# Moving the stores of finished rows from SyncE's queue to ScalarE's, in seven of eight batches of a graph attention layer

## The chip, the cores and the metric

One core of one Trainium2 chip runs the whole kernel. The metric is device time in microseconds (us) of one execution; lower is better.

## What is computed

The layer takes x (8 batches of 2048 rows by 512, float32), an adjacency matrix of 2048 by 2048 per batch (int32), a weight W (512 by 512) and a vector a of 1024 numbers:

```python
Wh = matmul(x, W)
s_i = Wh @ a[:512];  s_j = Wh @ a[512:]
e = leaky(s_i[:, :, None] + s_j[:, None, :])        # slope 0.2
e = where(adj > 0, e, -9e15)
attention = softmax(e, axis=1)                      # over the rows i
h = einsum('bij,bjf->bif', attention, Wh)
out = layernorm(x + leaky(h), axis=-1)              # mean and variance over the 512, eps 1e-5
```

## The kernel before, in words

Each batch is cut into 16 tiles of 128 rows. All five engines run one software pipeline whose unit is the step: `run(eng, step)` calls `step(b, l)` on every engine for the batches 0 to 6 with l from 4 to 19, and for the last batch with l from 4 to 11. l is counted from the start of batch b, so that l = 16 to 19 are the first four steps of the next batch's attention product, in which batch b is finished at the same time. Ahead of the loop stands an order written out call by call for the first steps of batch 0; behind it stands the end of the last batch. The order within a step is the order of the calls in each engine's own `step`.

What one step does on each engine:

- **TensorE** makes the product in `rows(mb, ml, k)`, k from 0 to 3. Each call adds 12 matmuls (four tiles of j, each as high by high, high by low and low by high halves in float16) into the PSUM bank `main[k]`. Behind k = 1 it runs `project` for the tile that lies four steps ahead: 12 more matmuls of the transposed x (`xt`) with W, line 728. A step is thus 60 matmuls.
- **ScalarE** (`act`): `split_prob` (`prob_hi`, L544), `exponential` (L528, L532), `split_x` (L569, high half of x for the tile that lies five steps ahead), `rectify` (L521), `keep_first` (L575; only in l = 16 to 19 and 0 to 3: the first copy of a bank into the row accumulator `acc`), `split_value` (`val_hi`, L550), `scale_rows` (L582, leaky of finished rows), `normalise` (L589, layer norm of finished rows) and the third `keep_first`.
- **VectorE**: `mask_score` (L933), `low_prob` (L943), `cast_mask` (L972), `low_x` (L987, low half of x), `low_value` (L955), `add_rows` (L1000), `moments` (L1007, L1012), and in l = 4 to 8 `sum_tile` (L862) for the row sums of the next batch.
- **GpSimd**: in l = 13 to 18, adds the residual (L450) and works out the reciprocal standard deviations of three tiles (L456 to L462).
- **SyncE** (`sp`) issues every DMA of the kernel, all in one queue, in the order of its `step`: `turn_mask` (two transposes of the mask), `load_adj`, `load_x`, `load_stat` or `load_resid` (x rows into `x_ring`), **`store`**, and last `turn_x` (L366, the transpose of `x_parts` into `xt`, for the tile that lies five steps ahead, the one that `project` takes a step later).

The rows are finished in six parts: `ENDS` is (0, 1), (2, 3, 4), (5, 6, 7), (8, 9, 10), (11, 12, 13), (14, 15), and `ends(b, l, after)` gives part e in step l = 12 + e + after. Part e is scaled in l = 12 + e, has its residual added and its moments taken in l = 13 + e, and is normalised and stored in l = 14 + e. So the stores 0 to 5 of a batch lie in l = 14 to 19. In step l, `turn_x` is for tile l + 5 of the batch, that is, in l = 14 to 19 for tiles 3 to 8 of the next batch.

Semaphores around the change: `norm_done` counts normalised tiles (ScalarE to SyncE), `stored[e]` counts landed stores of part e. `keep_first` of row tile `it` of the next batch writes `acc[:, it, :]` and so waits for the `stored` of the part that holds `it`:

```python
wait(act, main_done, b, IT * STEPS, it + 1)
wait(act, stored[next(e for e, ts in enumerate(ENDS) if it in ts)], b, 16, 0)
```

In l = 18 store 4 (tiles 11 to 13) is followed at the start of the next step by `keep_first` of tile 11; in l = 19 store 5 (tiles 14, 15) is followed at once, in the same step, by `keep_first` of tile 14. `turn_x` waits for `xlo_done` (VectorE's low half of x) and `proj_done`, and stands in SyncE's queue behind `store`, which waits for `norm_done`.

Of the kernel before, what the change touches and what calls it, by code (L numbers as in the profile page):

```python
# [5 lines left out]
def graph_attention_resnorm(nc, x, adj, w, a, out):  # L6
# [8 lines left out]
    STEPS = N // P  # L15
# [16 lines left out]
    ENDS = [(0, 1), (2, 3, 4), (5, 6, 7), (8, 9, 10), (11, 12, 13), (14, 15)]  # L32
# [13 lines left out]
    out_rows = out.rearrange("b (t p) d -> b p t d", p=P)  # L46
# [7 lines left out]
    with ctx:  # L54
        def sb(name, shape, dt=f32):
            return ctx.enter_context(nc.sbuf_tensor(name, shape, dt))
# [4 lines left out]
        def sem(name):  # L61
            return ctx.enter_context(nc.semaphore(name))
# [9 lines left out]
        acc = sb("acc", [P, STEPS, D])  # L72
# [68 lines left out]
        stored = [sem(f"stored{k}") for k in range(len(ENDS))]  # L141
# [34 lines left out]
        hleaky_done = sem("hleaky_done")  # L176
# [8 lines left out]
        norm_done = sem("norm_done")  # L185
# [17 lines left out]
        def lead(eng, *sems):  # L203
            for s in sems:
                eng.sem_inc(s, LEAD[s.name])

        def wait(eng, s, b, per_batch, count):

            v = b * per_batch + count + (LEAD.get(s.name, 0) if per_batch else 0)
            if v > 0:  # L210
                eng.wait_ge(s, v)

        def real(b, l, ahead):

            return 0 <= STEPS * b + l + ahead < STEPS * B
# [10 lines left out]
        def place(b, l):  # L226

            return b + l // STEPS, l % STEPS

        def x_tiles(b, l):  # L230

            return [place(b, l + SCORE)] if real(b, l, SCORE) else []
# [5 lines left out]
        def follows(b):  # L238

            return 0 <= b < B - 1  # L240

        def ends(b, l, after):

            e = l - END0 - after
            assert not (b == B - 1 and e >= 0)
            return e if 0 <= e < len(ENDS) else None
# [1 line left out]

        @block.sync
        def _(sp):  # L250
            lead(sp, *stored)
            for t in range(XT):
                sp.sem_inc(x_in[t % 2], 16)
            for k in range(MT):
# [6 lines left out]
            def load_stat(b, t):  # L261


                if t < RING:
                    if b > 1:
                        wait(sp, resid_done, b - 1, STEPS, 0)
                    else:
                        wait(sp, sums_vec, 1, 2 * STEPS, 0)
                        wait(sp, sums_act, 1, STEPS, 0)
                else:  # L270
                    wait(sp, sums_vec, b, 2 * STEPS, 2 * (t - RING + 1))
                    wait(sp, sums_act, b, STEPS, t - RING + 1)
                sp.dma_start(x_ring[:, t % RING, :], x_rows[b, t, :, :]).then_inc(xstat_in[t % RING], 16)
# [12 lines left out]
            def turn_mask(pb_, pt):  # L286

                if early(pb_, pt):
                    return
                r, h = pt // PAIR, pt % PAIR  # L290
                wait(sp, cast_done, pb_, CS * STEPS, CS * (pt + 1))
                for j in range(PAIR):
                    t = PAIR * r + j
                    wait(sp, score_done, pb_, STEPS, t - MT + 1)
                    sp.dma_start_transpose(
                        mask_t[:, t % MT, h * IH * P:(h + 1) * IH * P].rearrange("p (i q) -> p i q", q=P),
                        mask[:, pt % 2, j, :, :].rearrange("p i q -> p (i q)"),
                    ).then_inc(turned_in[t % MT][h], 16)

            def load_adj(pb_, pt):  # L300

                for c in range(CS):
                    k = CS * pt + c
                    r, ck = pt // PAIR, CS * (pt % PAIR) + c
                    wait(sp, cast_done, pb_, CS * STEPS, k - RING + 1)
                    sp.dma_start(
                        adj_sb[:, k % RING, :, :],
                        adj_rows[pb_, :, CR * ck:CR * ck + CR, r * PAIR * P:(r + 1) * PAIR * P],
                    ).then_inc(adj_in[k % RING], 16)

            def load_x(pb_, pt):

                wait(sp, xlo_done, pb_, STEPS, pt - 1)
                sp.dma_start(x_sb[:, pt % 2, :], x_rows[pb_, pt, :, :]).then_inc(x_in[pt % 2], 16)

            def write_row(b):


                wait(sp, row_turned, b - 1, 1, 1)
                wait(sp, row_in, b - 1, 16, 0)  # L320
                for q in range(P // SQ):
                    sp.dma_start(row.rearrange("(t q p) -> q t p", q=P // SQ, p=SQ)[q, 0:COLS, :],
                                 turned_columns[SQ * q:SQ * q + COLS, :]).then_inc(row_out, 16)

            def read_row(b):

                wait(sp, row_out, b - 1, 16 * (P // SQ), 16 * (P // SQ))
                wait(sp, rect_done, b - 1, STEPS, 0)
                wait(sp, max_read, b - 1, 1, 0)
                sp.dma_start(spread_row[:, b % 2, :],  # L330
                             row[0:COLS * P].rearrange("(o n) -> o n", o=1).to_broadcast([P, COLS * P])).then_inc(row_in, 16)

            def step(b, l):
                if real(b, l, CAST - 1):
                    turn_mask(*place(b, l + CAST - 1))
                if l == ROW_OUT and follows(b):
                    write_row(b + 1)
                if real(b, l, CAST + 1):
                    load_adj(*place(b, l + CAST + 1))
                if l == ROW_OUT and follows(b):  # L340
                    read_row(b + 1)
                if real(b, l, TURN):
                    load_x(*place(b, l + TURN))
                if follows(b):

                    for t in SUMS.get(l + 1, ()):
                        load_stat(b + 1, t)
                if l == LAST - 1 and follows(b + 1):

                    for t in SUMS[FIRST]:  # L350
                        load_stat(b + 2, t)
                e = ends(b, l, 0)
                if e is not None:
                    for t in ENDS[e]:
                        load_resid(b, t)
                e = ends(b, l, 2)
                if e is not None:
                    store(b, e)
                for x_tile in x_tiles(b, l):
                    turn_x(*x_tile)  # L360

            def turn_x(pb_, pt):
# [4 lines left out]
                    xt[:, pt % 2, :, :].rearrange("p s (k q) -> p (s k) q", q=P),  # L367
                    x_parts[:, pt % 2, :, :].rearrange("p s d -> p (s d)"),
                ).then_inc(xt_in[pt % 2], 16)

            def store(b, e):

                t, n = ENDS[e][0], len(ENDS[e])
                wait(sp, norm_done, b, STEPS, t + n)
                sp.dma_start(out_rows[b, :, t:t + n, :], acc[:, t:t + n, :]).then_inc(stored[e], 16)

            for k in range(GROUPS):
                target = early_hi[:, GT * (k + 1):GT * (k + 2), :] if k < GROUPS - 1 else x_ring[:, :, :]
# [38 lines left out]
            for t in range(STEPS + RING):  # L417
                if t < STEPS:
                    load_resid(B - 1, t)
                if t >= RING and t % 2:  # L420

                    n = t - RING - 1
# [52 lines left out]

        @block.scalar
        def _(act):
            lead(act, hleaky_done, norm_done)

            def take_wa(s):  # L480

# [103 lines left out]
            def normalise(b, e):  # L585

                wait(act, rstd_done, b, len(ENDS), e + 1)
                for k, t in enumerate(ENDS[e]):
                    nc.scalar.activation(acc[:, t, :], acc[:, t, :], ACT.Identity, bias=offset[:, e % 2, k:k + 1],  # L589
                                         scale=rstd[:, e % 2, k:k + 1]).then_inc(norm_done, 1)  # L590

            def step(b, l):
                def rows(l, k):

                    mb, ml = place(b, l)
                    if real(b, l, 0) and ml < GT:
                        keep_first(mb, IT * ml + k)

                if real(b, l, SPLIT):
                    split_prob(*place(b, l + SPLIT))  # L600
                rows(l - 1, IT - 1)
                if real(b, l, SCORE):
                    exponential(*place(b, l + SCORE))
                    for x_tile in x_tiles(b, l):
                        split_x(*x_tile)
                if real(b, l, RECT):
                    rectify(*place(b, l + RECT))
                rows(l, 0)
                if follows(b):
                    for t in SUMS.get(l, ()):  # L610
                        sum_tile(b + 1, t)
                rows(l, 1)
                if real(b, l, SPLIT):
                    split_value(*place(b, l + SPLIT))
                e = ends(b, l, 0)
                if e is not None:
                    for t in ENDS[e]:
                        scale_rows(b, t)
                e = ends(b, l, 2)
                if e is not None:  # L620
                    normalise(b, e)
                rows(l, 2)


# [72 lines left out]
            for t in range(STEPS + 2):  # L697
                if t < STEPS:
                    scale_rows(B - 1, t)
                if t >= 2:  # L700

                    n = t - 2
# [502 lines left out]
```

## Time and profile before

| | us |
|---|---|
| median of three runs (lowest to highest) | 1727.43 (1724.88 to 1731.44) |
| the profiled execution, its own time | 1730.69 |
| its span, first to last instruction | 1728.9 |
| TensorE busy | 1681.5 (97% of the span) |
| VectorE busy | 1491.3 (86%) |
| ScalarE busy | 1246.2 (72%) |
| GpSimd busy | 398.6 (23%) |
| mean granted TensorE clock | 0.992 |

Times in rows are counted from the first instruction of the span. "DVE" is VectorE, "ACT" ScalarE, "POOL" GpSimd, "PE" TensorE, and "SPq" a DMA instruction in SyncE's queue, with the time that its issue took and not the transfer's. A number in square brackets behind a row is the idle time of that engine ahead of the instruction, and what ended it. An instruction that the profile shows for 0.38 us on PE starts 0.22 us behind the one before it, since matmuls overlap.

### The profile page before, as it was taken

What the parts mean: (1) busy time and instruction counts of PE and PEld (TensorE: products, weight loads), DVE (VectorE), ACT (ScalarE), POOL (GpSimd) and SP (SyncE); (2) the same over time, 40 slices, a digit from 0 to 9 for tenths busy, and PEclk for the clock granted to TensorE, in tenths of its full rate; (3) what the DMA queues carried; (4) which work ended last, traced back from release to release, by engine and by line L of the source; (5) the groups of instructions that cost most, each with busy time, mean ns of one, the idle gap of its engine ahead of it and who ended that gap; (6) DMA issues with size and microseconds to landing.
All of it is one profiled execution on the core that took longest, in us unless ns stands there. A gap on an engine that the chain in (4) does not pass through costs nothing. (4 is left out here: it accounts for less than half of the span.)

```text
span 1728.9 us, 23805 instructions
## 1 busy us (share of the span) xinstructions
PE 1681.5 (97%) x7796; PEld 766.1 (44%) x7796; DVE 1491.3 (86%) x2302; ACT 1246.2 (72%) x1552; POOL 398.6 (23%) x321
## 2 busy tenths in 40 slices
PE   4999999999999999999999999999999999999998
PEld 3444444444444444444444444444444444444443
DVE  8889889798987989889796997979979798896748
ACT  7887579766797667966688765886669775797524
POOL 0000047100470005600065001740027200371002
PEclk7999999999999999999999999999999999999999
DMA  9998869878799797998879888798978988798315
GB/s 278 212 254 218 221 181 269 230 205 227 206 261 248 192 228 210 274 226 199 226 217 262 231 199 223 215 267 216 222 197 251 242 223 206 197 261 225 91 37 171
DMA packets 606164, 376.74 MB, mean 218 GB/s; under 512 B 408536, under 2 KB 539608, under 8 KB 605144
## 3 DMA queue, kind: packets, MB, share of 16 engines
q1 hardware_dynamic: 606040, 375.22, 82.3%
q8 instruction: 62, 1.02, 0.3%
q14 instruction: 62, 0.51, 0.1%
HBM read 242.94 MB, written 33.62 MB: 160 GB/s over the span
## 5 line engine op out<-in xcount | busy, mean ns | idle before, releaser
L759 PE MATMUL main<-val_hi,prob_hi 128*128 128x512 f16 x2032 | 770.1, 379 | 0.6 <-DVE val_lo L955 0.6
L761 PE MATMUL main<-val_hi,prob_lo 128*128 128x512 f16 x2032 | 770.1, 379 | 0.0
L760 PE MATMUL main<-val_lo,prob_hi 128*128 128x512 f16 x2032 | 770.1, 379 | 0.0
L450 POOL TENSOR_TENSOR acc<-acc,x_ring 128x512 f32<-128x512 f32 x112 | 177.2, 1607 | 959.2 <-ACT acc L582 959.2
L728 PE MATMUL proj<-w_hi,xt 128*128 128x512 f16 x1024 | 327.3, 381 | 17.0 <-DMA xt<-x_parts 11.1
L943 DVE TENSOR_TENSOR prob_lo<-score,prob_hi 128x2048 f16<-128x2048 f32 x124 | 283.6, 2287 | 55.9 <-ACT prob_hi L544 55.9
L1000 DVE TENSOR_TENSOR acc<-main,acc 128x512 f32<-128x512 f32 x384 | 261.9, 682 | 51.8 <-PE main L761 48.8
L759 PEld LDWEIGHTS main<-val_hi,prob_hi 128*128 128x128 f16 x2032 | 198.8, 98 | 241.3 <-issue 2.0
L761 PEld LDWEIGHTS main<-val_hi,prob_lo 128*128 128x128 f16 x2032 | 198.8, 98 | 239.9
L760 PEld LDWEIGHTS main<-val_lo,prob_hi 128*128 128x128 f16 x2032 | 198.8, 98 | 239.3
L933 DVE CUSTOM_DVE_ANT_0 score<-mask_t,score 128x2048 f32<-128x2048 bf16 x124 | 286.4, 2310 | 0.0
L544 ACT ACTIVATE prob_hi<-score 128x2048 f16<-128x2048 f32 x124 | 235.8, 1902 | 54.5 <-PE main L761 54.4
L532 ACT ACTIVATE score<-score,negm 128x2048 f32<-128x2048 f32 x124 | 248.3, 2003 | 4.1
L521 ACT ACTIVATE score<-spread_row,s 128x2048 f32<-128x2048 f32 x124 | 246.5, 1989 | 0.0
L972 DVE TENSOR_SCALAR mask<-adj_sb 128x1024 bf16<-128x1024 int32 x248 | 205.1, 828 | 4.0 <-DMA adj_sb<-in_adj 4.0
L528 ACT ACTIVATE negm<-peak 128x1 f32<-128x1 f32 x128 | 25.7, 201 | 240.1 <-DVE peak L933 240.1
L728 PE MATMUL proj<-w_lo,xt 128*128 128x512 f16 x512 | 195.1, 381 | 0.0
L955 DVE SCALAR_TENSOR_TENSOR val_lo<-proj,inv,val_hi 128x512 f16<-128x512 f32 x128 | 95.6, 747 | 84.0 <-ACT val_hi L550 83.8
L728 PEld LDWEIGHTS proj<-w_hi,xt 128*128 128x128 f16 x1024 | 100.6, 98 | 145.3 <-DMA xt<-x_parts 21.6
L550 ACT ACTIVATE val_hi<-proj,inv 128x512 f16<-128x512 f32 x128 | 86.9, 679 | 96.4 <-PE proj L728 96.3
L456 POOL TENSOR_SCALAR vareps<-mv 128x3 f32<-128x3 f32 (+1 forms) x42 | 91.9, 2187 | 209.7 <-DVE mv L1012 199.2
L987 DVE SCALAR_TENSOR_TENSOR x_parts<-x_sb,small,x_parts 128x512 f16<-128x512 f32 x123 | 120.0, 976 | 23.0 <-ACT x_parts L569 23.0
(91 smaller groups left out, 1106.8 us busy)
## 6 DMA issues: line engine op xcount, KB each, us to landing
adj_sb<-in_adj SPq DMA_DIRECT2D x256, 512.0 KB, 4.7
x_ring<-in_x SPq DMA_DIRECT2D x240, 256.0 KB, 5.1
x_sb<-in_x SPq DMA_DIRECT2D x123, 256.0 KB, 5.3
out_y<-acc SPq DMA_DIRECT2D x28, 768.0 KB, 4.0
out_y<-acc SPq DMA_DIRECT2D x21, 512.0 KB, 3.1
spread_row<-row SPq DMA_DIRECT2D x7, 1088.0 KB, 9.2
mask_t<-mask SPq DMA_TRANSPOSE x248, 3.3
prob_hi<-in_x SPq DMA_DIRECT2D x3, 1024.0 KB, 10.0
```

The lines of the kernel that those rows point to most:

```text
L450: nc.gpsimd.tensor_tensor(acc[:, t, :], acc[:, t, :], x_ring[:, t % RING, :], ALU.add).then_inc(resid_done, 1)
L521: nc.scalar.activation(score_of(b, t), si[:, b % 2, :], ACT.Prelu, bias=s2[:, b % 2, t:t + 1], alpha=ALPHA).then_inc(rect_done, 1)
L532: nc.scalar.activation(score_of(pb_, pt), score_of(pb_, pt), ACT.Exp, bias=negm[:, q:q + 1], accum_out=colsum[:, q:q + 1]).then_inc(exp_do ...
L544: nc.scalar.activation(prob_hi[:, pt % (2 * GT), :], score_of(pb_, pt), ACT.Copy).then_inc(phi_done, 1)
L728: last = nc.tensor.matmul(proj[:, :], xt[:, pt % 2, side, k * P:(k + 1) * P], r_[:, k, :], start=(k == 0 and n == 0), stop=(k == KT - 1 an ...
L759: nc.tensor.matmul(main[k][:, :], ph, val_hi[:, first + j, :], start=(j == 0), stop=False)
L760: nc.tensor.matmul(main[k][:, :], ph, val_lo[:, first + j, :], start=False, stop=False)
L761: last = nc.tensor.matmul(main[k][:, :], pl, val_hi[:, first + j, :], start=False, stop=(j == GT - 1))
L933: nc.vector.tensor_tensor_reduce(out=score_of(pb_, pt), in0=flipped, in1=score_of(pb_, pt), scale=1.0, scalar=-3.0e38, op0=ALU.add, op1=AL ...
L943: nc.vector.tensor_tensor(prob_lo[:, pt % (2 * GT), :], score_of(pb_, pt), prob_hi[:, pt % (2 * GT), :], ALU.subtract).then_inc(plo_done, 1)
L972: nc.vector.tensor_scalar(target.rearrange("p j i q -> p i j q"), adj_sb[:, k % RING, :, :].rearrange("p i (j q) -> p i j q", q=P), 0.0, M ...
L1000: nc.vector.tensor_tensor(acc[:, it, :], main[k][:, :], acc[:, it, :], ALU.add).then_inc(freed_vec, 1)
```

## The change

SyncE's `step` loses `store`; ScalarE's `step` calls the same `store` behind `normalise`, with its wait and its DMA on ScalarE's queue. The last batch's stores, behind the loop, stay with SyncE. The initial count of the `stored` semaphores is set by ScalarE in place of SyncE.

```diff
@@ -248,7 +248,6 @@
         @block.sync
         def _(sp):
-            lead(sp, *stored)
...
-                e = ends(b, l, 2)
-                if e is not None:
-                    store(b, e)
                 for x_tile in x_tiles(b, l):
                     turn_x(*x_tile)
...
-            def store(b, e):
-
-                t, n = ENDS[e][0], len(ENDS[e])
-                wait(sp, norm_done, b, STEPS, t + n)
-                sp.dma_start(out_rows[b, :, t:t + n, :], acc[:, t:t + n, :]).then_inc(stored[e], 16)
...
         @block.scalar
         def _(act):
-            lead(act, hleaky_done, norm_done)
+            lead(act, hleaky_done, norm_done, *stored)
...
+            def store(b, e):
+
+                t, n = ENDS[e][0], len(ENDS[e])
+                wait(act, norm_done, b, STEPS, t + n)
+                act.dma_start(out_rows[b, :, t:t + n, :], acc[:, t:t + n, :]).then_inc(stored[e], 16)
...
                 e = ends(b, l, 2)
                 if e is not None:
                     normalise(b, e)
+                    store(b, e)
                 rows(l, 2)
```

## Rows read from the trace of the kernel before

**Rows 1.** The page, busy time by engine.
```profile
PE 1681.5 (97%) x7796; PEld 766.1 (44%) x7796; DVE 1491.3 (86%) x2302; ACT 1246.2 (72%) x1552; POOL 398.6 (23%) x321
```

**Rows 2.** Who waited for whom, TensorE: total us, times, longest us.
```profile
PE proj L728 <- DMA xt<-x_parts: 11.1, 13, 2.1
```

**Rows 3.** Seven batch ends, 36 us each: stretch, length, busy time by engine, clock, DMA.
```profile
265.00:301.00 36.00, 34.93 (x163) 15.70 (x162) 32.03 (x41) 33.61 (x43) 28.04 (x20) 1.00 0.93 260
...
1522.00:1558.00 36.00, 35.40 (x165) 15.87 (x164) 32.25 (x43) 33.98 (x44) 28.04 (x20) 1.00 0.94 261
sum 252.00, PE 246.76 PEld 110.39 DVE 225.16 ACT 237.62 POOL 196.31; mean PE 35.25 PEld 15.77 DVE 32.16 ACT 33.95 POOL 28.05
```

**Rows 4.** Who waited for whom, SyncE's queue: total us, times, longest us.
```profile
SPq L375 <- ACT acc L589: 157.5, 42, 4.7
```

**Rows 5.** Timeline of SyncE's queue at store 2 of the first batch.
```profile
279.00 0.39 SPq L375 DMA_DIRECT2D out_y<-acc  x1
279.49 2.00 SPq L366 DMA_TRANSPOSE xt<-x_parts  x1
```

**Rows 6.** Timeline of VectorE: the low half of the x tile that is turned there.
```profile
271.96 1.76 DVE L987 SCALAR_TENSOR_TENSOR x_parts<-x_sb,small,x_parts 128x512 f16<-128x512 f32 x1
```

**Rows 7.** Timeline of TensorE a moment later.
```profile
283.26 0.38 PE L761 MATMUL main<-val_hi,prob_lo 128*128 128x512 f16 x1
284.71 0.39 PE L728 MATMUL proj<-w_hi,xt 128*128 128x512 f16 x1 [1.07 <-DMA xt<-x_parts]
```

**Rows 8.** Timeline of ScalarE at the first batch's end, and one row of the third's.
```profile
255.05 0.20 ACT L528 ACTIVATE negm<-peak 128x1 f32<-128x1 f32 x1 [1.84 <-DVE peak L933]
...
265.61 1.91 ACT L544 ACTIVATE prob_hi<-score 128x2048 f16<-128x2048 f32 x1 [0.55 <-PE main L761]
...
276.75 2.22 ACT L589 ACTIVATE acc<-acc,offset,rstd 128x512 f32<-128x512 f32 x3
278.87 0.58 ACT L575 ACTIVATE acc<-main 128x512 f32<-128x512 f32 x1
...
300.52 0.69 ACT L550 ACTIVATE val_hi<-proj,inv 128x512 f16<-128x512 f32 x1 [0.47 <-PE proj L728]
...
307.36 0.60 ACT L575 ACTIVATE acc<-main 128x512 f32<-128x512 f32 x1 [1.76 <-DMA out_y<-acc]
...
313.54 0.68 ACT L550 ACTIVATE val_hi<-proj,inv 128x512 f16<-128x512 f32 x1
...
320.76 0.60 ACT L575 ACTIVATE acc<-main 128x512 f32<-128x512 f32 x1 [5.14 <-DMA out_y<-acc]
...
718.44 0.69 ACT L550 ACTIVATE val_hi<-proj,inv 128x512 f16<-128x512 f32 x1 [0.26 <-PE proj L728]
```

**Rows 9.** Landing of line 375: first batch's stores 4 and 5, then all 42.
```profile
DMA to landing us min/median/max: 3.9/3.9/3.9
...
DMA to landing us min/median/max: 5.0/5.0/5.0
...
DMA to landing us min/median/max: 3.0/3.9/5.6
```

**Rows 10.** VectorE in two stretches behind store 5: stretch, length, busy, clock, DMA.
```profile
312.00:327.00 15.00, 7.00 (x8) 1.00 1.07 282
327.00:379.60 52.60, 52.60 (x98) 1.00 0.84 219
```

**Rows 11.** Six mid-batches, 48 us each, columns as in rows 3.
```profile
367.00:415.00 48.00, 47.28 (x219) 21.15 (x218) 46.67 (x82) 32.54 (x42) 0.00 (x0) 1.00 0.82 214
...
sum 288.00, PE 281.52 PEld 126.31 DVE 276.24 ACT 191.46 POOL 0.00; mean PE 46.92 PEld 21.05 DVE 46.04 ACT 31.91 POOL 0.00
```

**Rows 12.** Timeline of TensorE in the first of them, tile 14.
```profile
402.31 0.39 PE L728 MATMUL proj<-w_hi,xt 128*128 128x512 f16 x1 [0.72 <-DMA xt<-x_parts]
```

**Rows 13.** Issue of line 366, SyncE's transposes of x: ns min, median, max.
```profile
L366 SPq DMA_TRANSPOSE xt<-x_parts x128: 1231/1247/3461, 32.9 to 1657.4; - x128
```

**Rows 14.** The same part of the last batch, columns as in rows 3.
```profile
1623.00:1671.00 48.00, 48.00 (x225) 21.77 (x223) 30.14 (x35) 21.78 (x21) 0.00 (x0) 1.00 0.23 56
```

## The prediction

> **What bounds the kernel now.** I read the page's busy times first: PE is busy 1681.5 us of a span of 1728.9 [rows 1], so at most 47 us could be had, and most of that lies in the start. The waits of TensorE come next: in the steady part it waits for one thing alone, the transposed x tile of `project`, 11.1 us in 13 waits [rows 2]. The stretches show where. Seven windows of 36 us, one at each batch end where stores 2 and 3 lie, hold 252 - 246.76 = 5.2 us of PE idle [rows 3]. Six windows of 48 us in the middle of the batches 1 to 6, around tiles 12 to 15, hold 288 - 281.52 = 6.5 us [rows 11]. Elsewhere between them PE runs without a gap. A visible gap understates its cost, since a matmul shown for 0.38 us holds PE for 0.22: the gap of 1.07 us has starts 1.45 us apart [rows 7], so it costs 1.23. With 0.16 us more for each of some 11 gaps, the batch ends lose about 7.0 us, and the middles, with 8 gaps, 7.8.
>
> The queue of SyncE tells why. The low half of the x tile is done at 271.96 + 1.76 = 273.7 [rows 6], yet its transpose is issued at 279.5, right behind store 2 at 279.0 [rows 5]. That store waited for ScalarE's normalisation, which ends at 276.75 + 2.22 = 278.97 [rows 8]. SyncE spends 157.5 us so, in 42 waits [rows 4]. The transpose lands as PE runs dry at 284.7 [rows 7].
>
> **What the change takes away.** With the store gone from SyncE, `turn_x` of tile 5 goes out at about 273.8, 5.7 us earlier, and every gap at the batch ends is covered even if its landing takes 3 us more. That is worth up to 7.0 us, 1.0 per batch. Nothing else is behind the store in SyncE's queue but this and the next step's mask transposes and loads; they go out earlier too, and their waits for free slots hold them as before.
>
> **Whether the gain stays.** Look at what follows. Behind store 5 `keep_first` of tile 14 waits for its landing, 5.14 us to 320.76, and `prob_hi`, `exponential` and `split_x` queue behind it [rows 8]. VectorE has only 7.0 us of work in the 15 us to 327.0, and from there to 379.6 it is busy for 52.60 of 52.60 us [rows 10]: four steps without a pause, at its own pace and not at PE's, with their start set by that landing. The transposes of tiles 9 to 13, and the long one for tile 14 after them, hang on this run of VectorE. PE waits at tile 14 again [rows 12]. So where PE gets there a microsecond earlier, it waits there a microsecond longer. In batches 1 to 6 the gain at the batch end is given back at tile 14 but for the spare left there in the trace (some 0.3 us in one batch, next to nothing in the others). What counts in those six is how far the chain normalise, store, landing, `keep_first`, VectorE's run moves. Only in the last batch, with no row sums to make and PE at 48.00 of 48.00 [rows 14], does the gain of 0.8 us stay.
>
> **The chain, term by term.** (a) *ScalarE's issue.* No DMA of ScalarE is in the trace. The nearest row is SyncE's store: 0.39 us, and the next instruction 0.10 behind it [rows 5]. ScalarE's instructions overlap by 0.10 (278.97 against 278.87 [rows 8]), which a wait for its own last write gives up. So c = 0.6 us per store. The lower end is 0.1, were the issue to run beside the engine. The upper end is 0.6 + 1.25, were it to wait for one of SyncE's transposes to be issued [rows 13]. I take 0.6, the like instruction's price.
> Stores 0 and 1 lie ahead of ScalarE waits of 1.84 and 0.55 us [rows 8], which cover them; if these were gone they would cost as much as the others. Stores 2 and 3 lie where ScalarE has no idle time, and push everything behind them. Stores 4 and 5 cost nothing on ScalarE, because it waits for their landing anyway. So 6 batches x 2 x 0.6 = 7.2 us. Against it stands the time in which ScalarE waits for PE at `val_hi` in l = 18: 0.47 us in the first batch, 0.26 in the third [rows 8], 2.8 over the six as I read the same place in each. PE comes earlier now, so this wait goes. Term (a): +4.4.
> (b) *Landing of store 4.* It moves alone today, since SyncE stands still until it is issued, and lands in 3.9 us [rows 9]. Now SyncE runs ahead, and its mask transposes, 1 MB of adjacency and 768 KB of x are being moved at that moment. Two-tile stores land in 3.0 us at best and 5.6 at worst [rows 9], so company costs 0 to 2.6. I take +1.0, nearer the lower end, as the whole store is short beside its latency. ScalarE's idle wait of 1.76 [rows 8] grows by it, and `val_hi` at 313.54, which has no idle ahead of it, moves. Six times 1.0: +6.0.
> (c) *Landing of store 5.* Today it stands in the queue behind three x loads: 5.0 us in the first batch and 5.6, the longest of all, in the sixth [rows 9], 4.5 in the mean of the six. In its own queue it need not wait for them, but shares with the adjacency loads. Bounds 3.0 and 5.6; I take 3.9, the median of all [rows 9]. Six times -0.6: -3.6.
> (d) Spare at tile 14: -0.35. The last batch: -0.8.
> Sum: 4.4 + 6.0 - 3.6 - 0.35 - 0.8 = +5.7 us. From the profiled execution's 1730.7 that gives 1736.4; from the median of the runs, 3.3 lower, 1733.1. I forecast **1733**, 0.3% above before. Half a per cent, 8.6 us, is about what a measurement of this kernel can tell from no change, so this counts as the same.
>
> The trace has one DMA queue, in which a store waits its turn behind x loads: 5.0 us against 3.0 [rows 9]. By the Trainium skill (DMA: Bandwidth & Descriptors, Queues, rings and completion order) each DMA engine takes turns between its queues by packets, so a second queue shares rather than waits. Terms (b) and (c) would then both be right in sign; with one shared order (c) would be 0 and the sum +9.3.
>
> **Rivals.**
> 1. *The issue itself is dear* (the other side, slower). After the change SyncE issues its mask transposes and adjacency loads just when ScalarE comes to stores 2 and 3: today they stand behind the store and `turn_x`, and they move ahead with it. If ScalarE's issue has to wait for SyncE's, c grows by anything to 1.25 us [rows 13]. For it: each step has two mask transposes and two loads. Against it: nothing in the trace shows two issuers, as there is one. At 0.8 more, 12 stores add 9.6: +15.3, 1743. It decides from c = 0.85 on. The Trainium skill speaks for this one (Perfetto Trace Analysis, DMA Instruction HWDGE): the block that makes descriptors is shared and locked for one sequencer at a time. No row here can show it.
> 2. *Company of the stores costs 2.6 us each time* [rows 9], on both landings: 1.6 x 6 = +9.6 on (b) and 1.7 x 6 = +10.2 on (c): 1753 if both are hit, 1743 if only store 4 is.
> 3. *The chain has slack that I don't see,* or lands earlier: ScalarE's issue is nearly free (c = 0.1) and store 4 lands as before. Then (a) is -1.6, (b) 0, and the sum is -6.3: 1721. If in addition the mid-batch gaps shrink with an earlier store 5, up to 1715. For it: the gaps at the batch ends go for certain. Against it: VectorE's run without a gap [rows 10] and PE's wait behind it [rows 12].
> 4. *Nothing moves:* SyncE's transpose of x held by something else. Against it: [rows 5, 6], 5.7 us apart with only the store between. 1727.
>
> **How the numbers follow.** The forecast's mechanism with c between 0.4 and 0.8 has 0.45, rival 1 0.25, rival 2 0.08, rival 3 0.18, rival 4 0.04. The range runs from 1720, rival 3, to 1746, over rival 1 and half of rival 2; for the forecast alone it is 1727 to 1740. Faster by over 0.5% (under 1718.8) needs the far end of rival 3: 0.10. Slower by over 0.5% (above 1736.1) holds rivals 1 and 2 and the upper part of the forecast: 0.38. Within it: 0.52.
>
> **What would show it.** Right: PE idle of nearly nothing in the seven windows [rows 3], and more than 6.5 us in the six [rows 11] (7.8 now with the hidden part; the sum says 7.8 + 6.2 given back + 6.5 added, about 20). SyncE's wait for L589 gone, `turn_x` issued right behind L987. ScalarE's row behind stores 2 and 3 starts 0.6 us after the normalisation ends; the wait for the landing of store 4 is near 2.8 us and that of store 5 near 4.5. Wrong: if the mid-batch windows show no more idle than before, the chain is not rigid, and the time falls by about 7 us. If ScalarE's gap at a store is over 0.85 us, rival 1 holds. If PE waits for anything but `xt`, I have missed a consumer.

## The result

The changed kernel takes 1741.41 us in the median of six runs (1739.69 to 1742.94), the kernel before 1727.63 beside it (six runs): ratio 1.0072, 95% interval 1.0058 to 1.0086. That is 12 to 14 us slower, and beyond the half per cent. The profiled execution spans 1741.1 us against 1728.9. The batch ends gained exactly what was forecast, and the middles lost more than that.

### The profile page after: what moved, and what is told of

Read it like the earlier page. It is cut to its first block and busy times, and to the rows that moved or that the text cites. A ratio compares the mean times of both kernels' runs of the same rounds, so it can differ in the third digit from the quotient of the medians.

```text
span 1741.1 us, 23805 instructions
## 1 busy us (share of the span) xinstructions
PE 1684.7 (97%) x7796; PEld 765.9 (44%) x7796; DVE 1501.2 (86%) x2302; ACT 1248.1 (72%) x1552; POOL 392.7 (23%) x321
## 5 line engine op out<-in xcount | busy, mean ns | idle before, releaser
L440 POOL TENSOR_TENSOR acc<-acc,x_ring 128x512 f32<-128x512 f32 x112 | 188.8, 1710 | 974.3 <-ACT acc L572 974.3
L969 DVE TENSOR_SCALAR mask<-adj_sb 128x1024 bf16<-128x1024 int32 x248 | 212.7, 859 | 4.8 <-DMA adj_sb<-in_adj 4.8
L984 DVE SCALAR_TENSOR_TENSOR x_parts<-x_sb,small,x_parts 128x512 f16<-128x512 f32 x123 | 123.5, 1005 | 27.4 <-ACT x_parts L559 27.4
```

Of the source, the lines that this page charges most:

```text
L440: nc.gpsimd.tensor_tensor(acc[:, t, :], acc[:, t, :], x_ring[:, t % RING, :], ALU.add).then_inc(resid_done, 1)
L969: nc.vector.tensor_scalar(target.rearrange("p j i q -> p i j q"), adj_sb[:, k % RING, :, :].rearrange("p i (j q) -> p i j q", q=P), 0.0, M ...
```

## The profile after

SyncE's queue comes first. The transpose of tile 5 no longer goes out behind the store. Here is the row of VectorE that makes its input:

```profile
272.53 1.76 DVE L984 SCALAR_TENSOR_TENSOR x_parts<-x_sb,small,x_parts 128x512 f16<-128x512 f32 x1
```

Who waited for whom, SyncE's queue (total us, times, longest), and its timeline below:

```profile
SPq L362 <- DVE x_parts L984: 272.7, 67, 9.6
```

```profile
275.87 1.23 SPq L362 DMA_TRANSPOSE xt<-x_parts  x1
277.20 2.66 SPq L294 DMA_TRANSPOSE mask_t<-mask  x2
```

The row of 157.5 us for normalisation [rows 4] has no successor. The transpose starts 1.6 us behind its input in this step and not 5.8 [rows 5, 6]; in the steps around it follows at once. The next lines show PE in the seven windows of the batch ends, and then in six windows of 90 us in the middles, both in the columns of [rows 3]. The windows of 90 us reach from tile 9 to tile 15, since PE now waits at more places; cut over the same tiles, the kernel before shows the 6.5 us of [rows 11] and no more:

```profile
sum 252.00, PE 252.00 PEld 114.19 DVE 237.23 ACT 229.83 POOL 189.15; mean PE 36.00 PEld 16.31 DVE 33.89 ACT 32.83 POOL 27.02
```

```profile
328.00:418.00 90.00, 87.19 (x403) 38.98 (x401) 88.37 (x160) 62.23 (x83) 0.00 (x0) 1.00 0.82 211
...
sum 540.00, PE 519.30 PEld 231.25 DVE 525.76 ACT 370.56 POOL 0.00; mean PE 86.55 PEld 38.54 DVE 87.63 ACT 61.76 POOL 0.00
```

No idle is left at the batch ends, against 5.2 us [rows 3]. In the middles PE is idle for 540 - 519.3 = 20.7 us. Counted from start to start of `project`, which also takes in what the overlap of the matmuls hides, the ends went from 7.0 to 0.0 and the middles from 7.8 to 26.5: +11.7, and that is the difference of the spans but for 0.6 us in the start.

TensorE's waits tell who waits at those places. They show a consumer that the prediction had not named, `main` behind `val_lo` at l = 8, which is made in the same run of VectorE:

```profile
PE proj L725 <- DMA xt<-x_parts: 12.8, 14, 2.3
PE main L709 <- DVE wacol L848: 9.8, 2, 9.5
PE main L756 <- DVE val_lo L952: 7.5, 6, 1.5
```

Now to the chain. This is ScalarE's timeline at the first batch's end, to be laid beside [rows 8]; "ACTq" is a DMA in its queue:

```profile
277.32 2.22 ACT L579 ACTIVATE acc<-acc,offset,rstd 128x512 f32<-128x512 f32 x3
279.57 0.38 ACTq L586 DMA_DIRECT2D out_y<-acc  x1
280.05 0.60 ACT L565 ACTIVATE acc<-main 128x512 f32<-128x512 f32 x1 [0.51 <-ACT acc L579]
...
301.56 0.68 ACT L540 ACTIVATE val_hi<-proj,inv 128x512 f16<-128x512 f32 x1
...
304.38 0.44 ACTq L586 DMA_DIRECT2D out_y<-acc  x1
...
309.72 0.60 ACT L565 ACTIVATE acc<-main 128x512 f32<-128x512 f32 x1 [2.41 <-DMA out_y<-acc]
...
315.90 0.68 ACT L540 ACTIVATE val_hi<-proj,inv 128x512 f16<-128x512 f32 x1
...
322.37 0.60 ACT L565 ACTIVATE acc<-main 128x512 f32<-128x512 f32 x1 [4.38 <-DMA out_y<-acc]
```

The issue takes 0.38 us, the engine stands for 0.51, and with the 0.10 of overlap that is lost the store costs 0.61. `val_hi` at 301.56 has no idle time ahead of it any more, where there were 0.47. The landings of line 586 are, for store 4 and store 5 of the first batch and for all 42:

```profile
DMA to landing us min/median/max: 5.3/5.3/5.3
...
DMA to landing us min/median/max: 4.3/4.3/4.3
...
DMA to landing us min/median/max: 3.5/5.3/7.2
```

Before, they were 3.9, 5.0 and a median of 3.9 [rows 9]. VectorE in the two stretches behind store 5 works as before [rows 10], only later, and PE, which was full then, has 2.2 us of idle in the second (columns as in [rows 3]):

```profile
314.00:328.50 14.50, 14.50 (x68) 6.57 (x67) 7.26 (x9) 10.09 (x14) 0.00 (x0) 1.00 0.76 203
328.50:381.00 52.50, 50.29 (x232) 22.40 (x231) 52.50 (x97) 37.11 (x53) 0.00 (x0) 1.00 0.80 206
```

Read at the same places in each of the six batches and measured from PE's `project` of tile 3, whose time no engine but PE sets, the chain moved so (us, sum over six batches against the kernel before; the table is worked out from the starts of the instructions, for the experiments too). Each of the first four columns is a stretch of the chain that begins where the one before it ends, and the last column, the start of VectorE's run, is their sum:

```
                                   issue of   to keep_first  to issue   to keep_first  VectorE's x_parts
                                   store 4    of tile 11     of store 5 of tile 14     of tile 9
the change                          +4.0        +8.4           0.0        -1.9           +10.5
e1  turn_x first, stores on SyncE   -3.8        +1.4           0.0        -3.7            -6.1
e2  SyncE held at store 4           +3.9        -0.2           0.0       +25.2           +28.9
e5  SyncE held at stores 4 and 5    +4.0        -0.2           0.0        -4.6            -0.8
e6  ScalarE delayed, before         +3.1        -0.7           0.0        +0.5            +2.8
e9  ScalarE issues 4 and 5          +0.4       +12.7           0.0        -2.3           +10.8
e10 ScalarE issues 0 to 3           +4.2        -0.6           0.0        -1.9            +1.6
```

## Experiments

Theory A is that of the prediction: six batches are timed by the chain from the normalisation over the landings of stores 4 and 5 to VectorE's run, and the change lengthens that chain by ScalarE's issues and by company on the DMA engines. Its rivals are that the loss is ScalarE's issue time alone (C), or that it comes from the second queue, or from SyncE running ahead, and ScalarE's time is hidden (B, D).

### Halves of the change

**e10: stores 0 to 3 with ScalarE, 4 and 5 with SyncE; e9: the reverse.**

```diff
                     normalise(b, e)
-                    store(b, e)
+                    if e in (0, 1, 2, 3):        # e9: (4, 5)
+                        store(b, e)
...
+                e = ends(b, l, 2)                # SyncE, ahead of turn_x
+                if e in (4, 5):                  # e9: (0, 1, 2, 3)
+                    t, n = ENDS[e][0], len(ENDS[e])
+                    wait(sp, norm_done, b, STEPS, t + n)
+                    sp.dma_start(out_rows[b, :, t:t + n, :], acc[:, t:t + n, :]).then_inc(stored[e], 16)
```

> The other half: ScalarE issues stores 0 to 3, SyncE the stores 4 and 5 ahead of turn_x as before. Theory A: the batch ends' 7.0 us go, ScalarE's issue time moves the chain by 4.0 us over six batches, the landings of stores 4 and 5 are as before: 4.0 - 0.35 - 0.8 = +2.9 us, ratio to before 1.0017. If the landings account for nothing and the issues for all: 1.007.

> Half of the change: ScalarE issues stores 4 and 5 only; stores 0 to 3 stay with SyncE ahead of turn_x. ScalarE issues nothing where it is full; the batch ends keep most of their 7 us of PE idle, since turn_x of tiles 3 to 6 stands behind stores 0 to 3 as before. Theory A: store 4 lands 1.4 us later than before (SyncE's loads are in flight beside it), store 5 0.3 earlier: +6.5 us on the chain of six batches, ratio to before 1.0035 to 1.004. Rival C (the loss is ScalarE's issue time at stores 2 and 3): 1.000.

Measured: e10 1.0006 (0.9994 to 1.0017), e9 1.0062 (1.0045 to 1.0079). The two add up to 1.0068, and the change is 1.0072. e10 has most of what was wanted (the batch ends' idle falls from 7.0 to 1.8 us) and all of ScalarE's issues where ScalarE is full (+4.2 on the chain), and it ends as no change. Its middles, windows of 90 us as above, and the landings of its stores 4 and 5, which SyncE issues (14 of them):

```profile
sum 540.00, PE 528.73 PEld 237.68 DVE 524.92 ACT 367.62 POOL 0.00; mean PE 88.12 PEld 39.61 DVE 87.49 ACT 61.27 POOL 0.00
```

```profile
DMA to landing us min/median/max: 3.6/3.9/5.3
```

Counted from start to start, these middles lose 13.4 us against 7.8, 5.6 more, though VectorE's run moved by only 1.6. The rest is what PE gained at the ends of the first six batches, 4.5 us, and gave back: theory A says 4.5 + 1.6 less the spare. So the giving back is seen here with the landings of stores 4 and 5 near what they were.

e9 issues nothing where ScalarE is full and has nearly the whole loss, so rival C falls. Its loss is larger than the 1.0035 to 1.004 that were expected, since store 4 landed later than forecast. The stores that ScalarE issues in e9, KB each and median us to landing, stand here below those that SyncE issues:

```profile
out_y<-acc SPq DMA_DIRECT2D x21, 768.0 KB, 4.0
out_y<-acc SPq DMA_DIRECT2D x14, 512.0 KB, 3.1
out_y<-acc ACTq DMA_DIRECT2D x7, 768.0 KB, 6.2
out_y<-acc ACTq DMA_DIRECT2D x7, 512.0 KB, 4.3
```

### Is it the company, or the queue?

**e2: the changed kernel, SyncE held at store 4; e5: at stores 4 and 5.** ScalarE still issues.

```diff
+                e = ends(b, l, 2)
+                if e in (4, 5):                  # e2: e == 4
+                    wait(sp, norm_done, b, STEPS, ENDS[e][-1] + 1)
                 for x_tile in x_tiles(b, l):
                     turn_x(*x_tile)
```

> The changed kernel, but SyncE stands still ahead of turn_x in l = 18 until part 4 is normalised, as it did before the change; ScalarE still issues all stores. Theory A: store 4 has the DMA engines to itself again and lands in 3.9 us in place of 5.3, so ScalarE's keep_first of tile 11 comes 1.4 us earlier in six batches: -8 us against the changed kernel, ratio to before about 1.0025. Rival C (the loss is ScalarE's issue time and nothing else): no difference from the changed kernel, ratio 1.007.

Measured: 1.0155 (1.014 to 1.017), 14 us slower than the changed kernel, where 8 faster were expected. Half of theory A is in it all the same: store 4 lands in 4.0 us in the first batch and in the five others. But SyncE, now behind with its transposes and loads, meets store 5 with them. Landing of stores 4 and 5 in the first batch, and of all 42:

```profile
DMA to landing us min/median/max: 4.0/4.0/4.0
...
DMA to landing us min/median/max: 8.2/8.2/8.2
...
DMA to landing us min/median/max: 3.5/5.4/11.1
```

Store 5 took 6.6 to 11.1 us in the six batches. This is what the -0.2 and +25.2 of the table stand for. The wait moved the collision, it didn't remove it.

> The changed kernel, but SyncE stands still ahead of turn_x in l = 18 and l = 19 until part 4 or 5 is normalised, so that both stores have the DMA engines to themselves for their first microseconds. Standing still at store 4 alone brought its landing to 4.0 us and pushed SyncE's backlog onto store 5, which landed in 6.6 to 11.2. Theory A (the landings are lengthened by what SyncE has in flight in its own queue, and PE's middles follow them): both land in about 4 us, only ScalarE's issue time is left (4.0 us over six batches, less 1.2 at the batch ends): ratio to before 1.001, at most 1.004; 10 to 13 us faster than the changed kernel. Rival C (a store on ScalarE's queue is slower in itself, whatever stands beside it): store 5 stays above 6 us and the ratio above 1.010.

Measured: 1.0009 (1.0001 to 1.0018). With SyncE held at both, both land fast (store 4 in 4.0 us in all six batches), so a store on ScalarE's queue is not slower in itself, which is what this expectation calls rival C. Store 5 of the first batch:

```profile
DMA to landing us min/median/max: 3.6/3.6/3.6
```

So of the change's loss next to nothing is left, though ScalarE's issue time (+4.0) is still paid; store 5, which landed 4.6 us sooner over the six batches than in the kernel before, makes up for it. The two stores aren't without company even so: by the packets of the trace, SyncE's queue moved 0.3 to 0.7 MB of loads beside store 5 in each of the six, and it landed in 3.2 to 4.6 us. So ScalarE's issue time alone is not the loss, here a second time.

### ScalarE's time alone

**e6: the kernel before, with one unread copy of 0.58 us on ScalarE behind parts 2 and 3.** The copy is added work and computes nothing of the layer.

```diff
                     normalise(b, e)
+                    if e in (2, 3):
+                        nc.scalar.activation(idle_out[:, e - 2, :], w_hi[:, 0, :], ACT.Copy)
```

> The kernel before (all stores with SyncE), with one ScalarE copy of 512 columns that nobody reads, 0.58 us, behind the normalisation of parts 2 and 3: ScalarE's issue time alone, without a second DMA queue. Added work, not part of the computation. Theory A: 12 x 0.58 - 2.8 (ScalarE's wait for PE in l = 18) = +4.2 us, ratio 1.0024, shown as store 4 being issued 0.4 to 0.9 us later after PE's tile 3 in six batches. Rival D (ScalarE's time is hidden, the whole loss was the queue): 1.000. If nothing absorbs it: 14 x 0.58 = 8.1 us, 1.0047.

Measured: 1.0013 (1.0003 to 1.0023). That is just under the 1.0024 that was expected. Store 4 is issued 3.1 us later over six batches, where 4.2 were expected. So the term is real, it is near the size that its row gave, and it is small.

**e3: the changed kernel with one more small DMA behind stores 2 and 3.**

```diff
                     store(b, e)
+                    if e in (2, 3):
+                        act.dma_start(scrap[2 * b + e - 2], half[:, 0:1]).then_inc(scrapped, 16)
```

> The changed kernel with one more DMA issued by ScalarE behind each of the stores 2 and 3: 512 bytes to a scratch tensor, which nobody waits for. Theory A: each costs ScalarE about 0.45 us where it has no idle time, 12 of them count (the last batch's are free): +5.4 us against the changed kernel, ratio to before 1.010. Theory B (the loss comes from the DMA queues, ScalarE's time is hidden): no difference, 1.007.

Measured: 1.0343 (1.0325 to 1.0362), +47 us against the changed kernel where 5.4 or nothing was expected. It doesn't answer its question, because the small DMA is not small. Its line in the issues (KB each, median us to landing), and three stretches of the first batch end (last two columns: DMA share, GB/s):

```profile
scrap<-half ACTq DMA_DIRECT2D x14, 0.5 KB, 11.5
```

```profile
296.00:298.00 2.00, 2.00 (x11) 0.91 (x10) 2.00 (x1) 1.97 (x3) 2.00 (x2) 1.00 1.21 332
298.00:305.00 7.00, 7.00 (x35) 3.14 (x33) 6.35 (x11) 6.83 (x10) 2.32 (x1) 1.00 0.95 56
305.00:312.00 7.00, 4.26 (x20) 1.76 (x18) 5.13 (x5) 2.40 (x2) 4.80 (x4) 1.00 1.11 288
```

For 7 us the DMA engines are shown busy and move 56 GB/s, and PE then stands for lack of `xt`. All that was added is 128 pieces of 4 bytes to HBM, twice per batch. The Trainium skill (DMA: Bandwidth & Descriptors, Specifications) says that pieces below 512 B are written by reading and writing back. The run shows the price and not that mechanism. e6 took the place of this experiment.

### Is the chain what times the middles?

**e4: the changed kernel, with the calls of `keep_first` that wait for a landing moved behind work that doesn't wait; e8: the same on the kernel before.** `rows` in ScalarE's `step` is what calls `keep_first`.

```diff
                 if real(b, l, SPLIT):
                     split_prob(*place(b, l + SPLIT))
-                rows(l - 1, IT - 1)
+                if l == FIRST and b:
+                    rows(l - 1, IT - 2)
+                if l != LAST - 1:
+                    rows(l - 1, IT - 1)
                 if real(b, l, SCORE):
                     exponential(*place(b, l + SCORE))
+                    if l == LAST - 1:
+                        rows(l - 1, IT - 1)
...
-                rows(l, 2)
+                if l != LAST - 1:
+                    rows(l, 2)
```

> The changed kernel, with the calls of keep_first that wait for a landing moved behind work that doesn't: tile 11 behind the exponential of the same step, tile 14 behind split_prob of the next step. Theory A: the waits of 2.4 and 4.4 us are filled with 2.4 and 1.9 us of work, VectorE's run starts up to 4.3 us earlier in six batches, PE idle in the middles falls from 26.5 us to about 4 to 6: -20 us against the changed kernel, ratio to before about 0.996. Theories B and C: no difference, 1.007.

> The kernel before with only the calls of keep_first moved. Theory A: the middles' 7.8 us of PE idle fall to about 2 to 3, the batch ends' 7.0 us stay, since turn_x still stands behind the stores: -5 us, ratio 0.997. If the batch ends and the middles were one budget, so that what is won in one is lost in the other: 1.000.

Measured: e4 0.9933 (0.9921 to 0.9945), 23 us faster than the change without it, and again 0.9939 (0.9926 to 0.9952) in e11; e8 0.996 (0.9942 to 0.9978). Nothing was taken away from any engine or transfer, only an order on ScalarE. In e4 the middles' loss, counted from start to start, falls from 26.5 to 3.1 us, in e8 from 7.8 to 0.3, while e8's batch ends keep their 7.0. PE in e4's middles, in e8's middles and at e8's batch ends:

```profile
sum 540.00, PE 537.41 PEld 243.12 DVE 514.01 ACT 355.83 POOL 0.00; mean PE 89.57 PEld 40.52 DVE 85.67 ACT 59.31 POOL 0.00
```

```profile
sum 540.00, PE 539.96 PEld 244.58 DVE 513.12 ACT 355.82 POOL 0.00; mean PE 89.99 PEld 40.76 DVE 85.52 ACT 59.30 POOL 0.00
```

```profile
sum 252.00, PE 246.58 PEld 110.34 DVE 226.21 ACT 236.61 POOL 196.25; mean PE 35.23 PEld 15.76 DVE 32.32 ACT 33.80 POOL 28.04
```

So ScalarE's waits for the landings time the middles.

**e1: SyncE keeps the stores, behind `turn_x`; e7: the same with `keep_first` moved as in e4.**

```diff
+                for x_tile in x_tiles(b, l):
+                    turn_x(*x_tile)
                 e = ends(b, l, 2)
                 if e is not None:
                     store(b, e)
-                for x_tile in x_tiles(b, l):
-                    turn_x(*x_tile)
```

> SyncE keeps the stores, but issues turn_x ahead of the store in each step; ScalarE issues nothing. Theory A (the chain: the landings of stores 4 and 5 start VectorE's run of four steps, and PE waits for that run in the middle of the next batch): the 7.0 us of PE idle at the batch ends go, and come back in the middle of batches 1 to 6; ScalarE's wait for PE ahead of val_hi in l = 18 (2.8 us over the six) is what is really won, with 0.35 of spare and 0.8 in the last batch: about -3.9 us, ratio 0.998 to the kernel before, PE idle in the middles near 11 us. Theory B (the loss of the change comes from the second DMA queue or from SyncE running ahead, and the middles do not depend on the batch ends): -7 us, ratio 0.996, middles as before. Should the middles get worse because SyncE runs ahead: ratio above 1.000.

> Stores with SyncE, turn_x ahead of the store, and the calls of keep_first that wait for a landing moved behind work that doesn't wait. Theory A: no PE idle at the batch ends, and in the middles only what the long landing of tile 14's transpose leaves (the changed kernel with the same move had 3.1 us left): 1718, ratio 0.993 to 0.994, the same as the changed kernel with that move, since both have reached PE's own time. If the second queue itself costs something even where the landings are covered: this one is faster than that one, 0.991.

Measured: e1 0.9965 (0.9952 to 0.9978), e7 0.9916 (0.9903 to 0.993). e1 removes the 7.0 us at the ends and leaves 8.5 in the middles, where theory A expected 11 and theory B the 7.8 of before. Its time, too, agrees with B's 0.996 and lies just beside A's 0.998, so e1 does not part the two; e10 and e8 do. By theory A the difference is that store 5 landed 3.7 us sooner over the six batches than before. Whether those landings would be as short in another run of e1 isn't known: they differ by up to 2 us from batch to batch in the kernel before, though in the two kernels that were run twice (e4 and e11, e7 and e12) the sums over the six differ by 0.1 and 0.9 us. Next to the change e1 is the cleaner way to the same end. e7's windows of 90 us in the middles:

```profile
sum 540.00, PE 539.59 PEld 244.28 DVE 508.56 ACT 349.01 POOL 0.00; mean PE 89.93 PEld 40.71 DVE 84.76 ACT 58.17 POOL 0.00
```

PE loses 0.7 us from the second batch to the last, counted from start to start. The expectation gave 0.993 to 0.994 if e7 and e4 were equal, and 0.991 if e7 was faster; 0.9916 lies nearer the second, and e12 below bears it out.

**e11, e12: e4 and e7 again, on one chip.**

> The changed kernel with keep_first moved, as before, now on the same chip as the next one: 0.993 to the kernel before. PE has 3 us of idle left in the middles, two of them behind the long landings of tile 14's transpose.

> Stores with SyncE behind turn_x and keep_first moved, on the same chip as the one before it: 0.991 to 0.992, 2 to 3 us faster than that one if ScalarE's issues (0.6 us each) still delay VectorE's run; equal to it if PE's own time bounds both.

Measured: e11 1718.27 us, 0.9939; e12 1715.35 us, 0.9923 (0.991 to 0.9936), so 2.9 us between them. The intervals of the two ratios touch, but every run of e12 is under every run of e11 on the same chip. Over six batches VectorE's run starts 2.9 us later in e11, and store 4 is issued 4.0 us later than in the kernel before, in e12 3.7 us earlier. That fits ScalarE's issues as the reason, and no run shows it apart. e7 and e12 are the fastest version: 0.8% under the kernel before, 1.5% under the change.

## Why the prediction was right or wrong

- **What bounds the kernel, and what the change takes away.** Right: 7.0 us at the batch ends, all gone.
- **The gain is given back in the middles.** Right. e10 shows the giving back (5.6 us with VectorE's run only 1.6 later), and e8 and e4 that the middle follows the waits for the landings. The sum said about 20 us for the middles; they have 26.5.
- **Term (a), ScalarE's issue, +4.4.** Right: c = 0.61, the shift +4.0, and in e6 +3.1 without any DMA.
- **Term (b), landing of store 4, +6.0.** The step that failed: it measured +8.4. I took 1.0 us for the company of other transfers, near the lower end of my bounds of 0 to 2.6. It cost 1.1 to 1.4 in five batches of the six and 2.2 in the third. In e9 it went to 2.1 on average, with single landings of 8 to 9 us, so the upper bound was too low as well. "Nearer the lower end, as the whole store is short beside its latency" was a preference, not a row.
- **Term (c), landing of store 5, -3.6.** Right in sign, half in size: -1.9. The reason given for it is not borne out. In e10 SyncE issues store 5 behind its x loads as before, and it is the same -1.9; in e1, in that same queue, it is -3.7. So the sign was partly luck, and why the store lands sooner stays open. By the Trainium skill (DMA: Bandwidth & Descriptors, Queues, rings and completion order) each DMA engine takes turns between its queues. The +8.4 of (b) agrees with it, and so does the table below, where both queues move bytes in the same microsecond (307 and 308); (c) doesn't speak for it.
- **Term (d) and the last batch.** Right: -0.8 in the last batch.
- **Not in the sum.** The chain with (d) makes 10.5 - 1.15 = 9.3, and the spans differ by 12.2. A fall of TensorE's clock in batch 6 has 1.7 of it (below), the start 0.6, the landings of tile 14's transpose 0.5.
- **The forecast of no measurable change** was wrong: 1733 against 1741.4, within the range of 1720 to 1746. With terms (b) and (c) as measured the sum would have been 4.4 + 8.4 - 1.9 - 1.15 = +9.8, or 1737, on the slower side of the half per cent.
- **Rival 1** has the nearest number, 1743, for a wrong reason. ScalarE's issue took 0.38 to 0.46 us in 42 stores and ScalarE stood 0.51 to 0.57 us behind each but store 5, far under the 0.85 from which that rival decides. The rule of the lock (the Trainium skill, Perfetto Trace Analysis, DMA Instruction HWDGE) may hold, but no issue of a store waited long enough to show it. The small DMAs of e3 took 0.51 to 1.99 us to issue, and no run shows by what.
- **Rival 2** also has 1743, for the case that company hits store 4 alone. That is what happened, at 1.4 us a batch in the mean and not 2.6; at store 5 no time was added. **Rival 3** fell, and **rival 4** too.
- The prediction named as a sign of error that PE would wait for anything but `xt`. It does, 7.5 us for `val_lo` in six waits. `val_lo` is made in the same VectorE run, so the chain stands. But the kernel before has one such wait too, at 1419.1 in the middle of batch 6, so the prediction's "it waits for one thing alone" was misread from its own trace:

```profile
PE main L759 <- DVE val_lo L955: 0.6, 1, 0.6
```

What stays open: which of SyncE's transfers make a store on the other queue land in 5 us or in 9. The bytes that each queue's packets carried, per microsecond, summed from the trace of the change (store issued at 304.4) and of e9 (store issued at 723.2), show a pattern and not its cause:

```
        SyncE's queue            ScalarE's queue
        <=256 B    larger        larger
304     190 KB       0 KB          0 KB
305     128          0           149
306       0          1           293
307       0         49           186
308       0        127           154
...
724     275          0             2
725      13          0             4
726       1          0            10
727      36          0            53
728       9          0            82
729      18          0           342
```

In the change the store starts once the transposes (the pieces of 256 B) end, and then shares with the adjacency loads. In e9 both queues together move 11 to 91 KB per microsecond for four microseconds, where either alone moves 200 to 400. The kernel before, with one queue, has such a patch too, from 319 to 320 (44 KB in it). Part of the wait lies ahead of the store's first packet: it came 0.9 us behind the issue at e5's store 4, 1.2 to 2.2 us at the change's, and 3.1 to 4.0 us at e2's store 5, each over the six batches. That it needs transposes in flight was not tried apart.

## What to carry to other kernels

When a DMA is moved to another engine's queue because it blocks its own, ask who waits for its landing: here two of the six stores are awaited within microseconds, and the blocked queue had been keeping the DMA engines clear for them. Reordering within the queue (transpose first, store second) gave the gain with little of the company (the landings of store 4 cost 1.4 us over six batches and not 8.4), and moving the waiting instruction behind work that doesn't wait gave as much again. A gain at one stall of a pipeline is kept only as far as the next stall isn't set by another engine's run.

## What the runs showed of the hardware

- A DMA of 512 bytes in 128 pieces of 4 bytes, from SBUF to HBM, landed in 10.8 to 14.3 us, and other transfers crawled for 7 us beside it (e3).
- Held back until the last moment, SyncE's backlog made a 512 KB store take 6.6 to 11.1 us, where 3.0 is the least seen (e2).
- TensorE's granted clock can fall behind a short stall in the middle of a full kernel. In the change, PE waited 2.30 us at 1461.4, and the stretch behind it ran at 0.57 of full speed, that is, for the most part at 1.2 GHz and not 2.4; the step took 1.7 us longer. Three stretches, the clock in the third column from the right:

```profile
1452.00:1462.00 10.00, 7.70 (x36) 3.35 (x35) 9.38 (x13) 6.28 (x8) 0.00 (x0) 1.00 0.91 256
1462.00:1466.00 4.00, 4.00 (x13) 1.51 (x11) 1.93 (x7) 1.08 (x2) 0.00 (x0) 0.57 0.98 283
1466.00:1476.00 10.00, 10.00 (x48) 4.47 (x46) 8.28 (x10) 6.99 (x7) 0.00 (x0) 1.00 1.00 247
```

  A wait of 2.19 us in the same execution had no such fall behind it, and one of 2.14 us in e9 had, so the length of the wait alone doesn't decide.
